# A DMA in place of TensorE for turning the rounded y of a gated recurrence and FFN

### What is the reference?

```python
# attention-like recurrence, B = 16, S = 256, D = 256
def step(carry, xs):
    r, state = carry
    qt, kt, vt = xs
    r = decay * r + kt * vt
    inp = (qt * r).reshape(B, D) @ Wi.T + bi
    gate = jax.nn.sigmoid(inp @ Wg.T + bg)
    blended = gate * state + (1.0 - gate) * inp
    state = jnp.tanh(blended @ A.T + inp @ Bm.T)
    return ((r, state), state @ Wo.T + bo)

def _act_quant(x):
    scale = 127.0 / jnp.clip(jnp.max(jnp.abs(x), axis=-1, keepdims=True), 1e-05)
    return jnp.clip(jnp.round(x * scale), -128.0, 127.0) / scale

def ffn(x):                      # w_gate, w_up: 1024 x 256, w_down: 256 x 1024
    gate = silu(bitlinear(x, w_gate))
    return bitlinear(gate * bitlinear(x, w_up), w_down)   # bitlinear: act_quant(x) @ ternary(w).T

x = x + recurrence(layernorm(x), ctx, ctx)
x = x + ffn(layernorm(x))
```

### What does the change do?

For tiles 0 to 27 the two transposes of y on TensorE are left out. ScalarE casts `y_round` to a bf16 tile `yq` in SBUF (`y_cast`), and SyncE issues a DMA transpose from `yq` to `yq_t`. The cast stands ahead of the second silu half, where `y_integers` stood one recurrence step later, behind it. On VectorE `y_rounded` and `candidate` change places around the step's `kept_high`. On TensorE the down blocks 5 to 7 of tile p-5 move forward by up to two slots and the first gate products and the first up product of tile p-2 move back. Tiles 28 to 31 are turned on TensorE as before.

```diff
+TURNED_ON_PE = TILES - 4
...
+        yq = sb("yq", [P, DIM], BF16)
...
+        def after_yq_t(eng, tile):
+
+            if tile >= 0:
+                eng.wait_ge(yq_t_done, 16 * min(tile + 1, TURNED_ON_PE) + max(tile + 1 - TURNED_ON_PE, 0))
+
...
+            def turn_y(tile):
+                if not active(tile) or tile >= TURNED_ON_PE:
+                    return
+                after(sp, y_t_done, tile)
+                after(sp, u_done[1], tile - 1)
+                after(sp, g_done[1], tile - 1)
+                sp.dma_start_transpose(yq_t[:, :, :], yq[:, :]).then_inc(yq_t_done, 16)
...
                 turn_h(p)
+                turn_y(p + 3)
                 store(p - 1)
...
+            def y_cast(tile):
+                if not active(tile):
+                    return
+                after(act, y_round_done, tile)
+                after_yq_t(act, tile - 1)
+                nc.scalar.activation(yq[:, :], y_round[:, :], ACT.Copy, bias=-MAGIC_16).then_inc(y_t_done, 1)
+
...
                 prepare(p - 1, 4)
+                y_cast(p - 2)
                 silu_half(p - 3, 1)
                 new_state(p - 1, 5)
                 prepare(p - 1, 5)
-                y_integers(p - 2)
                 gate_in_units(p)
...
                     y_scaling(p - 2)
-                    candidate(p)
+                    y_rounded(dve, p - 2)
                     kept_high(p - 1, 5)
                     kept_here(p - 1, 5)
                     prepare(p - 1, 5)
-                    y_rounded(dve, p - 2)
+                    candidate(p)
...
-                    after(pe, yq_t_done, tile)
+                    after_yq_t(pe, tile)
...
                 prepare(p - 1, 6)
-                inner_product(p - 2, wgate_q, g_bank, g_done, 0, 0)
+                for n in range(5, 7):
+                    down_block(p - 5, n)
                 cand_product(p, 3)
                 in_product(p + 1, 0)
                 hi_products(p - 1, 7)
                 lo_products(p - 1, 7)
                 prepare(p - 1, 7)
+                down_block(p - 5, 7)
+                inner_product(p - 2, wgate_q, g_bank, g_done, 0, 0)
+                in_product(p + 1, 1)
                 inner_product(p - 2, wgate_q, g_bank, g_done, 0, 1)
-                in_product(p + 1, 1)
-                inner_product(p - 2, wup_q, u_bank, u_done, 0, 0)
                 hi_products(p, 0)
                 lo_products(p, 0)
                 prepare(p, 0)
-                for n in range(5, 8):
-                    down_block(p - 5, n)
+                inner_product(p - 2, wup_q, u_bank, u_done, 0, 0)
                 out_product(p - 1, 0)
                 out_product(p - 1, 1)
...
                 hi_products(p, 5)
-                turn_y(p - 1, 0)
+                if p - 1 == TURNED_ON_PE:
+                    turn_y(p - 1, 0)
                 lo_products(p, 5)
                 prepare(p, 5)
                 down_block(p - 4, 4)
-                turn_y(p - 1, 1)
+                if p - 1 == TURNED_ON_PE:
+                    turn_y(p - 1, 1)
```

### What did one profiled run look like?

How to read it: one execution, slowest core, us unless ns; L and a number is a source line. 1 busy time by engine, 2 the same in 40 slices (tenths; PEclk the granted TensorE clock), 3 DMA queues, 4 the chain that set the end, 5 groups by cost and what they waited for, 6 DMA issues and landing times.

```text
span 382.2 us, 16724 instructions
## 1 busy us (share of the span) xinstructions
PE 366.8 (96%) x5880; PEld 328.1 (86%) x5970; DVE 336.8 (88%) x1299; ACT 269.9 (71%) x721; POOL 221.9 (58%) x693
## 2 busy tenths in 40 slices
PE   7999999999999999999999999999999999999985
PEld 3888888999998989899999998999999989998643
DVE  5788999999998999899989999999999989977985
ACT  3868677777777777677777776777777767766664
POOL 3246556666766666666666666666666666754420
PEclk9999999999999999999999999999999999999999
DMA  7911132134222344342243433331333332310241
GB/s 250 398 57 44 43 71 56 20 84 87 65 65 57 72 85 85 88 84 68 69 51 71 84 87 86 85 81 34 75 69 86 84 86 59 57 41 19 45 83 42
DMA packets 51924, 30.31 MB, mean 79 GB/s; under 512 B 34305, under 2 KB 50817, under 8 KB 51457
## 3 DMA queue, kind: packets, MB, share of 16 engines
q1 hardware_dynamic: 50976, 27.93, 30.2%
q10 hardware_dynamic: 864, 1.31, 1.0%
HBM read 17.17 MB, written 4.19 MB: 56 GB/s over the span
## 4 chain that ended last, share of the span: by engine, by line
PE 84%; DVE 6%; issue 4%; ACT 2%; POOL 2%; DMA 1%; another core or an unknown queue 0%; DVEq 0%; SPq 0%; POOLq 0%; ACTq 0%
PE z_bank L1251 27%; PE z_bank L1303 15%; PE front L1283 8%; PE front L1296 7%; PE z_bank L1337 7%; PE down_bank L1428 7%; PE u_bank L1382 5%; PE g_bank L1382 3%; PE front L1348 2%; PE g_bank L1367 1%; PE g_bank L1360 1%; DMA ctx_in<-ctx_t 1%; ACT state L453 1%; DVE ret L856 1%; POOL kept_lo L247 1%
## 5 line engine op out<-in xcount | busy, mean ns | idle before, releaser
L239 POOL TENSOR_TENSOR kept<-state,scaled_gate 128x32 f32<-128x32 f32 x215 | 56.5, 263 | 99.9 <-ACT state L453 97.6
L453 ACT ACTIVATE state<-z_bank 128x32 f32<-128x32 f32 x256 | 50.5, 197 | 81.7 <-PE z_bank L1251 76.0
L1251 PEld LDWEIGHTS z_bank<-kept_hi,a_part 128*128 128x128 f16 x2040 | 84.1, 96 | 20.0 <-ACT z_bank L512 5.7
L1251 PE MATMUL z_bank<-kept_lo,a_part 128*128 128x16 f16 x2040 | 90.3, 170 | 1.2 <-POOL kept_lo L247 0.6
L1251 PE MATMUL z_bank<-kept_hi,a_part 128*128 128x16 f16 x2040 | 89.2, 170 | 1.9 <-ACT z_bank L512 0.2
L1251 PEld LDWEIGHTS z_bank<-kept_lo,a_part 128*128 128x128 f16 x2040 | 68.8, 96 | 5.9 <-POOL kept_lo L247 1.9
L804 DVE TENSOR_TENSOR kept_hi<-state,scaled_gate 128x32 f16<-128x32 f32 x255 | 49.3, 193 | 22.9 <-ACT state L453 18.2
L247 POOL TENSOR_TENSOR kept_lo<-kept,kept_hi 128x32 f16<-128x32 f32 x215 | 53.1, 247 | 22.9 <-DVE kept_hi L804 8.3
L1428 PE MATMUL down_bank<-w_q,hq_t 128*128 128x256 bf16 x256 | 55.6, 270 | 0.6 <-ACT hq_t L566 0.5
L529 ACT ACTIVATE silu<-g_bank,gu_step 128x512 f32<-128x512 f32 x64 | 44.0, 687 | 13.7 <-remote 12.1
L942 DVE TENSOR_TENSOR h<-silu,u_bank 128x256 f32<-128x256 f32 x120 | 49.6, 415 | 0.5 <-issue 0.3
(11 more groups left out here) (112 smaller groups left out, 747.4 us busy)
## 6 DMA issues: line engine op xcount, KB each, us to landing
x_in<-x SPq DMA_DIRECT2D x32, 128.0 KB, 2.5
ctx_in<-ctx_t SPq DMA_DIRECT2D x32, 128.0 KB, 3.0
x_res<-x SPq DMA_DIRECT2D x32, 128.0 KB, 2.6
out<-x_out SPq DMA_DIRECT2D x32, 128.0 KB, 1.7
w_f<-w_gate SPq DMA_DIRECT2D x1, 1024.0 KB, 8.5
w_f<-w_up SPq DMA_DIRECT2D x1, 1024.0 KB, 9.8
w_f<-w_down SPq DMA_DIRECT2D x1, 1024.0 KB, 11.0
hq_t<-hq SPq DMA_TRANSPOSE x30, 3.5
```

The lines of the kernel that those rows point to most:

```text
L239: ops.tensor_tensor(kept[:, :, :], state_before(eng, tile, s), scaled_gate[tile % 2][:, :, s, :], ALU.mult).then_inc(kept_done[s], 1)
L453: nc.scalar.activation(state[tile % 2][:, :, s, :], z[tile % 2][:, :, s, :], ACT.Tanh, scale=z_scale).then_inc(state_done[s], 1)
L1251: last = nc.tensor.matmul(z[tile % 2][:, n, s, :], a_part[part][:, k, n * P:(n + 1) * P], kept_part[:, k, :], start=False, stop=True, skip ...
```

### What were the times without the change?

| what | value |
|---|---|
| time, median of 3 runs | 385.09 us (385.01 to 385.5) |
| time of the profiled execution | 384.02 us, span 382.2 us, granted clock 1.00 |
| busy over the span | PE 96%, PEld 86%, DVE 88%, ACT 71%, POOL 58% |
| busy from 120 to 300 us (180 us) | PE 176.78, DVE 164.73, ACT 131.93, POOL 116.84 us |
| chain that ended last | PE 84%, DVE 6%, issue 4%, ACT 2%, POOL 2%, DMA 1% |
| of it, the transposes of y, line 1360 | 1% |
| DMA, issue to landing, median | store of x_out 1.7 us, load of x_in 2.5 us |
| the DMA that turns h, on SyncE's queue | issue takes 1.23 us, 256 KB, landing 3.0 to 4.8 us |

### Did it help?

The edit cost 1.1% of the run time.

The changed kernel took 389.81 us (388.7 to 392.31), the kernel before 385.29 us beside it; the ratio is 1.0112, 95% interval 1.0057 to 1.0167. It is slower by about 4.3 us. The profiled execution took 390.6 us.

The account below looks back on a forecast made before the run. TensorE was taken to bound the steady phases; two transposes of y, 0.13 us a tile over 28 tiles, give 3.6 us, less 0.6 us for the recurrence loop: 385.1 - 3.0 = 382.1 us, range 380.6 to 386.5 us.

Parts of the forecast that it names:

- the gain: On TensorE: two transposes of y leave, 0.07 and 0.06 us in the chain, 0.13 us a tile, 3.6 us over 28.
- the claim that no wait takes its place: On TensorE: y's DMA, estimated at 2.4 us, fits the 3.2 us left, so TensorE should not wait.
- What bounds the kernel: Steady phases: TensorE, busy 176.78 of 180 us with 84% of the chain; what leaves it shortens a phase.
- The recurrence loop: Recurrence steps: a few tenths of slack in each, so 0.6 us of the 3.6 us saved is taken off.
- The path of y: ScalarE cast ends near 198.2 us, SyncE issues near 198.4 us, first gate product at 201.67 us; 3.2 us left.
- The estimate of 2.4 us: DMA that turns y: put between a plain store's 1.7 us and the 3.5 us of h's turn.
- The turn of h: DMA of h: goes out later, lands near 206.0 us, while its down block on TensorE comes near 206.8 us.
- The delay of 0.8 us: SyncE's issue of h's DMA: goes out some 0.8 us later than in the kernel before, from 201.72 us.
- The way named as the strongest to a slower kernel: y's DMA lands after 3.5 us; TensorE waits 0.3 us in 28 tiles, 8.4 us; about 390 us; slower overall 0.19.

### Why was the prediction wrong?

The main cause of the 4.3 us: with one more DMA in SyncE's queue ScalarE waited for late turns of h and TensorE for late turns of y, and what the DMA took from TensorE was worth almost nothing. Over 25 phases of the trace (one tile each) the changed kernel took 277.75 us, the kernel before 272.55 us; the changed order with y still turned on TensorE took 271.68 us, 6.1 us less than the changed kernel, and measured no different from before (ratio 1.0005). With the turn of h put ahead of the turn of y in SyncE's queue 4.2 of these 6.1 us went. When TensorE, besides, took the y of the tile before and so never waited for the DMA just issued, the rest of 1.8 us went too, with every DMA still in place. Two steps of the prediction failed: the gain, which was taken from TensorE's share, and the claim that no wait takes its place, for the turn of h above all.

- **What bounds the kernel.** The prediction took TensorE for the limit, from its 98% busy time and its 84% of the chain of waits, and held that what leaves it shortens a phase. That step failed. In the step with the second transpose the loop from state to state, over ScalarE, GpSimd and TensorE, took 1.31 us with it and 1.31 us without. TensorE's other work ended just as GpSimd's `kept_lo` came, and the chain of waits, which names one engine at a time, counted that work. Without the transpose the products of `kept_hi` started 0.11 us sooner, but those of `kept_lo` stood, in both kernels, 0.06 us behind GpSimd.
- **The gain.** It was put at 0.07 + 0.06 = 0.13 us a tile, 3.6 us in all, 0.6 us taken off for the loop. With the transposes left out and nothing put in their place the undisturbed phase fell from 10.83-10.84 us to 10.81-10.82 us: 0.02 us a tile, about 0.6 us in all, and that kernel took 384.92 us beside 385.82 us (ratio 0.9971, 0.9939 to 1.0003). Its 25 phases, 272.57 us, were no shorter than before, since ScalarE waited twice for the turn of h, 1.0 us in all. The recurrence loop was named as a loss of 0.6 us, a term without a row behind it, with a few tenths of slack in each step; in the two steps with the transposes 0.02 us and nothing could be had, so the loop took nearly all.
- **The path of y.** The prediction had the cast end in ScalarE's idle time, the DMA issued right behind it, landing 2.4 us later, and TensorE not waiting. The typical tile agrees: issue at 202.02 us, 0.13 us behind the end of the cast (201.47 + 0.42 us), median landing 2.3 us, first gate product due some 3.1 us after the issue. The Trainium skill, "DMA: Bandwidth & Descriptors", section "Anatomy of one DMA — SWDGE (gpsimd) path", puts the fixed part of a DMA at about 2.0 us; it is fitted there on GpSimd's path, and this case's 2.3 us for 64 KB from SyncE's queue lies close to it. The estimate of 2.4 us was good for the median; it was used for all tiles. Six of 28 landed after 3.0 to 4.1 us, and for the four slowest, 3.7 to 4.1 us, TensorE's weight loads waited 3.2 us in all. That landings spread was to be seen before: the turn of h ranged from 3.0 to 4.8 us.
- **The turn of h.** The prediction saw that it would go out later and land near 206.0 us, and compared this with TensorE's down block near 206.8 us. It left out the next writer. The buffer that the DMA reads, hq, is a single one, and ScalarE was due to write it again at 205.97 us. In the kernel before it landed at 205.3 us (201.72 + 3.6), 0.7 us ahead of that; by the prediction's own figure nothing was left. Of the two slowest landings before, 4.80 and 4.84 us, one left 0.26 us and the other nothing. The delay of 0.8 us was sized well, where no issue was held up it was 0.6 us (from the start of the cast to the issue 6.56 us, before 5.97 us). In the changed kernel ScalarE waited six times, 3.8 us in all, up to 0.89 us at once: four times for landings of 4.95 to 5.15 us, twice for issues that came 7.9 and 8.0 us behind the cast's start. TensorE's down block, which the prediction had looked at, waited three times, 0.8 us in all. A second hq buffer removed ScalarE's waits and 2.9 us over the 25 phases. A transposing DMA added to the kernel before, read by nobody, brought nine such waits and a ratio of 1.0072.
- **The place in the queue.** SyncE issues in order and takes 1.17 us for the turn of y, then a store and three loads, then 1.24 us for the turn of h. In one tile it took 8.0 us (198.79 to 206.79) from the start of h's cast to the issue of its turn in the changed kernel, of them 1.9 us for the issue of one load, 6.6 us (195.14 to 201.72) before and 1.1 us (198.86 to 199.93) with the turn of h ahead. The Trainium skill, "DMA: Bandwidth & Descriptors", section "Anatomy of one DMA — SWDGE (gpsimd) path", says that "DMA engines do not wait on semaphores" and that such a wait happens on the issuing sequencer; the trace agrees, since h, cast by 199.84 us, went out at 206.79 us, behind the turn of y, which SyncE issued at 202.02 us when y was cast.
- **The way named as the strongest to a slower kernel** had y's DMA land after 3.5 us in every tile, 390 us. The time, 389.81 us, came out there by coincidence: 24 of the 28 landed in time, and the larger part of the loss came from h's.

The range, 380.6 to 386.5 us, missed the 389.81 us because it stood on two small margins, 0.8 us for the turn of y (3.2 less 2.4 us) and 0.8 us for h's down block (206.8 less 206.0 us), both from middle values of landings whose spread before was 1.8 us.

### What carries over to other kernels?

Before pricing work that leaves a busy engine, look in its step for the operation that comes last from the other engines: here the next product started 0.06 us behind it, and the work that was removed bought nothing. Before adding a DMA to a queue, list every transfer behind it, and for each both its readers and the next writer of its source buffer, and compare their margins with the largest landing in the trace and not with the median. Issue first what is ready first: here the turn of h had been ready 2 us before the turn of y that stood ahead of it.

### What did the runs show of the hardware?

- Issuing a DMA transpose from SyncE took 1.17 us for 128x256 bf16 and 1.24 us for four times the data; a store or load issue took 0.33 to 0.6 us in most cases and up to 2.1 us in a few, and what held those stays open. The landing took a median of 2.3 us against 3.4 us. In issue time, another small transpose in the queue costs nearly as much as a large one.
- Landings of one and the same transfer spread by 1.8 to 2.4 us (y 2.3 to 4.1, h 3.0 to 5.2 us), with or without the added DMA (h 3.0 to 4.8 us before, 3.0 to 5.4 us with the transposes of y left out and no DMA added). Landings of h over 4.9 us came four times in the changed kernel, twice without the transposes and never before. What delays the late ones stays open; no run took it apart.
- The start differs from execution to execution: the first state of the recurrence came at 14.0 to 14.5 us in six profiles and at 16.8 to 17.0 us in two, and runs of the kernel before fall into 384.1 to 385.5 us and 386.1 to 387.9 us. Why stays open. A ratio near one here needs the phases of the trace beside it.
